# Perceiver attention: key tiles in groups of two, a half-row second score pass, and part of the softmax sums on TensorE

## The diff under test

- TensorE takes the scores of two key tiles (two heads each) as a group: four matmuls with `qhi` on all 128 rows, then four with `qlo` on the 64 rows that hold the head's high part of the key. The product of the two low parts is left out. Then two tiles are weighed, those of the group before; the last group of the first pass is weighed in the second.
- `probs` has four buffers instead of three; `qsq` shares the memory of the fourth.
- VectorE adds 10 of a pass's 12 probability tiles. The last two are summed over partitions straight from `probs` by matmuls with ones, into the bank of the denominators.
- The denominators of the first pass come after the first group of the second pass; on VectorE norms and choice move by one or two tiles.
- The last normalisation of all is done in two halves of the queries, and the output projection of that batch waits for each half alone.

```diff
+NPROB = 4
+KT_DVE = KT0 - 2
...
-            def scores(b, p, j):
-                for h in range(2):
+            def scores_two(b, p, j):
+                pairs = [(jj, h) for jj in (j, j + 1) for h in range(2)]
+                for jj, h in pairs:
                     hh = 2 * p + h
-                    bank = ring.take(pe, ("s", b, p, j, h))
-                    pe.matmul(bank, kstack[:, hh, j * P:(j + 1) * P], qhi[:, hh, :], start=True, stop=False)
-                    pe.matmul(bank, kstack[:, hh, j * P:(j + 1) * P], qlo[:, hh, :],
+                    bank = ring.take(pe, ("s", b, p, jj, h))
+                    pe.matmul(bank, kstack[:, hh, jj * P:(jj + 1) * P], qhi[:, hh, :], start=True, stop=False)
+
+                for jj, h in pairs:
+                    hh, high = 2 * p + h, slice(h * DH0, (h + 1) * DH0)
+                    pe.matmul(ring.bank(("s", b, p, jj, h)), kstack[high, hh, jj * P:(jj + 1) * P], qlo[high, hh, :],
                               start=False, stop=True).then_inc(unit_done, 1)
...
+            def weigh_two(b, p, j):
+                if j < 0:
+                    p, j = p - 1, KT0 + j
+                weigh(b, p, j)
+                weigh(b, p, j + 1)
...
             def denominators(b, p):
                 m = b * NPAIR + p
-                pe.wait_ge(psums_added, KT0 * (m + 1))
                 bank = ring.take(pe, ("den", b, p))
+                for j in range(KT_DVE, KT0):
+                    for h in range(2):
+                        pe.matmul(bank[h * DH0:(h + 1) * DH0, :], ones[:, 0:DH0], probs[:, step(b, p, j) % NPROB, h, :],
+                                  start=(j == KT_DVE), stop=False, skip_group_check=True)
+                pe.wait_ge(psums_added, KT_DVE * (m + 1))
                 for h in range(2):
                     last = pe.matmul(bank[h * DH0:(h + 1) * DH0, :], ones[:, 0:DH0], psums[:, m % 2, h * S:(h + 1) * S],
-                                     start=True, stop=True, skip_group_check=True)
+                                     start=False, stop=True, skip_group_check=True)
...
-                    pe.wait_ge(attn_evacuated, NPAIR * (b + 1))
+                    pe.wait_ge(attn_evacuated, NPAIR * (b + 1) + (i if b == B - 1 else 0))
...
                 for p in range(NPAIR):
-                    for j in range(KT0):
-                        scores(b, p, j)
-                        if j >= 2:
-                            weigh(b, p, j - 2)
+                    for j in range(0, KT0, 2):
+                        scores_two(b, p, j)
+                        if j or p:
+                            weigh_two(b, p, j - 2)
+                        if j == 0 and p == 1:
+                            denominators(b, 0)
...
-                        if j == 3 and p == 1:
-                            denominators(b, 0)
                         if j == 10 and p == 1 and b:
                             ranks(b - 1)
-                    weigh(b, p, KT0 - 2)
-                    weigh(b, p, KT0 - 1)
+                weigh_two(b, 1, KT0 - 2)
                 denominators(b, 1)
...
             def exps(b, p, j):
                 n = step(b, p, j)
-                if n >= 3:
-                    act.wait_ge(pv_done, n - 2)
-                    act.wait_ge(psums_added, n - 2)
+                if n >= NPROB:
+                    act.wait_ge(pv_done, n - NPROB + 1)
+                    wait_summed(n - NPROB)
...
+                if m == B * NPAIR - 1:
+                    dve.wait_ge(pv_done, KT0 * (m + 1))
+                    for i in range(2):
+                        half = slice(i * S // 2, (i + 1) * S // 2)
+                        ins = dve.reciprocal(rden[:, half], ring.bank(key)[:, half])
...
+                        dve.tensor_tensor(attnT[:, p, half], acc_psum[:, m % 2, half], rden[:, half], ALU.mult).then_inc(attn_evacuated, 1)
+                    return
...
                     for j in range(KT0):
-                        add_probs(b, p, j)
+                        if j < KT_DVE:
+                            add_probs(b, p, j)
                         if j == 1 and p == 0 and b:
                             normalize(("h", b - 1))
-                        if j == 10 and p == 0 and b + 1 < B:
+                        if j == 9 and p == 0 and b + 1 < B:
                             normalize(g + 4)
-                        if j == 4 and p == 1:
+                        if j == 2 and p == 1:
                             normalize_attention(b, 0)
-                        if j == 7 and p == 1 and b:
+                        if j == 6 and p == 1 and b:
                             choose(b - 1)
```

More of the change, by code:

```diff
@@ L215, in build @@
         qn = place(at, "qn", [P, TB, D])
-        qsq = place(at, "qsq", [P, TB, D])
         ssq = place(at, "ssq", [P, TB * H0])
@@ L225, in build @@
         lbias = place(at, "lbias", [P, 1])
-        probs = place(at, "probs", [P, 3, 2, S])
+        probs_at = at[0]
+        probs = place(at, "probs", [P, NPROB, 2, S])
+        qsq = nc.alloc_sbuf_tensor_at("qsq", [P, TB, D], F32, offset=probs_at + (NPROB - 1) * 2 * S * 4)
         psums = place(at, "psums", [P, 2, 2 * S])
@@ L597, in weigh @@
                     last = pe.matmul(acc_psum[h * DH0:(h + 1) * DH0, m % 2, :],
-                                     vals[:, j, (2 * p + h) * DH0:(2 * p + h + 1) * DH0], probs[:, n % 3, h, :],
+                                     vals[:, j, (2 * p + h) * DH0:(2 * p + h + 1) * DH0], probs[:, n % NPROB, h, :],
                                      start=(j == 0), stop=(j == KT0 - 1), skip_group_check=True)
                 last.then_inc(pv_done, 1)
+            def weigh_two(b, p, j):
[3 more added lines that the diff above has]
+                weigh(b, p, j + 1)
             def denominators(b, p):
                 m = b * NPAIR + p
-                pe.wait_ge(psums_added, KT0 * (m + 1))
                 bank = ring.take(pe, ("den", b, p))
+                for j in range(KT_DVE, KT0):
[3 more added lines that the diff above has]
+                pe.wait_ge(psums_added, KT_DVE * (m + 1))
                 for h in range(2):
                     last = pe.matmul(bank[h * DH0:(h + 1) * DH0, :], ones[:, 0:DH0], psums[:, m % 2, h * S:(h + 1) * S],
-                                     start=True, stop=True, skip_group_check=True)
+                                     start=False, stop=True, skip_group_check=True)
                 last.then_inc(unit_done, 1)
@@ L1291, in query_high, with wait_summed @@
                     act.activation(qhi[:, h, :], ring.bank(("qT", b, h)), ACT.Copy, scale=gqk[:, :]).then_inc(qhi_ready, 1)
+            def wait_summed(n):
+                m, j = divmod(n, KT0)
+                if j < KT_DVE:
+                    act.wait_ge(psums_added, KT_DVE * m + j + 1)
+                else:
+                    ring.wait_done(act, ("den",) + divmod(m, NPAIR))
             def exps(b, p, j):
                 n = step(b, p, j)
-                if n >= 3:
-                    act.wait_ge(pv_done, n - 2)
-                    act.wait_ge(psums_added, n - 2)
+                if n >= NPROB:
+                    act.wait_ge(pv_done, n - NPROB + 1)
+                    wait_summed(n - NPROB)
                 if p == 0 and j % TB == 0:
@@ L1302, in exps @@
                     ring.wait_done(act, key)
-                    act.activation(probs[:, n % 3, h, :], ring.bank(key), ACT.Exp,
+                    act.activation(probs[:, n % NPROB, h, :], ring.bank(key), ACT.Exp,
                                    bias=lbias[:, :] if j < TB else mbias[:, b, j - TB:j - TB + 1],
@@ L1721, in add_probs @@
                 else:
-                    dve.wait_ge(psums_added, n)
-                src = probs[:, n % 3, :, :].rearrange("p h q -> p (h q)")
+                    dve.wait_ge(psums_added, KT_DVE * m + j)
+                src = probs[:, n % NPROB, :, :].rearrange("p h q -> p (h q)")
                 dst = psums[:, m % 2, :]
@@ L1733, in normalize_attention @@
                 dve.wait_ge(attn_evacuated, m) if m else None
+                if m == B * NPAIR - 1:
[3 more added lines that the diff above has]
+                        ins = dve.reciprocal(rden[:, half], ring.bank(key)[:, half])
+                        if i == 0:
+                            link(ins)
+                        else:
+                            ins.then_inc(ring.evacuated(key), 1)
+                            ring.wait_evacuated(dve, key)
+                        dve.tensor_tensor(attnT[:, p, half], acc_psum[:, m % 2, half], rden[:, half], ALU.mult).then_inc(attn_evacuated, 1)
+                    return
                 dve.reciprocal(rden[:, :], ring.bank(key)).then_inc(ring.evacuated(key), 1)
```

## What the kernel has to compute

```python
xn = layernorm(x, ln_x_g, ln_x_b)
ln = layernorm(latents, ln_l_g, ln_l_b)
q = ln @ W_q
kv = jnp.concatenate([xn @ W_kv, ln @ W_kv], axis=1)
...
qn = rmsnorm(q, q_gamma) * SCALE
kn = rmsnorm(k, k_gamma)
sim = jnp.einsum('bhid,bhjd->bhij', qn, kn)
sim = jnp.where(full_mask[:, None, None, :], sim, neg)
attn = jax.nn.softmax(sim.astype(jnp.float32), axis=-1).astype(sim.dtype)
out = jnp.einsum('bhij,bhjd->bhid', attn, v)
out = out.transpose(0, 2, 1, 3).reshape(b, nl, INNER)
return out @ W_out + b_out
```

## Baseline

| | |
|---|---|
| time, median of 3 | 1001.45 us (1000.7 to 1002.17) |
| time of the profiled execution | 1001.12 us |
| its span | 999.4 us |
| PE busy | 840.0 us (84%) |
| DVE busy | 718.2 us (72%) |
| ACT busy | 468.9 us (47%) |
| chain that ended last, by engine | PE 58%, DVE 27%, ACT 5%, issue 4% |
| mean granted TensorE clock | 0.923 |

### Its profile

One profiled execution on the slowest core, in us unless ns is written; L12 is line 12 of the kernel. 1 busy time (PEld: TensorE's weight loads), 2 busy tenths in 40 slices (PEclk: granted clock), 3 DMA queues, 4 the chain that ended last, 5 costly groups with the idle time before them and its releaser, 6 DMA issues.

```text
span 999.4 us, 13075 instructions
## 1 busy us (share of the span) xinstructions
PE 840.0 (84%) x4098; PEld 579.9 (58%) x4098; DVE 718.2 (72%) x1904; ACT 468.9 (47%) x912; POOL 317.8 (32%) x351
## 2 busy tenths in 40 slices
PE   4899999999999999696997679989966517999990
PEld 2653574357435743475876346657654416888880
DVE  5788788898889777765554756667787976676765
ACT  2366456545654666351333234454523305676760
POOL 1100020012001100445552675243441455666640
PEclk9899999999999999977999799999997657999995
DMA  7000000000000000063996720000000412564617
GB/s 251 22 1 22 0 22 22 22 1 22 22 0 1 1 22 1 1 274 97 312 292 133 252 65 22 1 1 22 13 9 0 161 51 59 188 215 162 240 57 262
DMA packets 47923, 82.89 MB, mean 83 GB/s; under 512 B 5776, under 2 KB 36496, under 8 KB 47600
## 3 DMA queue, kind: packets, MB, share of 16 engines
q1 hardware_dynamic: 39664, 60.15, 17.3%
q0 software_dynamic: 7760, 20.85, 7.1%
q10 hardware_dynamic: 432, 1.05, 0.3%
HBM read 60.14 MB, written 21.89 MB: 82 GB/s over the span
## 4 chain that ended last, share of the span: by engine, by line
PE 58%; DVE 27%; ACT 5%; issue 4%; POOL 3%; DMA 2%; DVEq 0%; SPq 0%; ACTq 0%; POOLq 0%
PE acc_psum L597 7%; PE ring_psum L586 5%; PE ring_psum L962 5%; PE ring_psum L555 4%; PE ring_psum L981 3%; PE ring_psum L587 3%; PE ring_psum L540 3%; PE ring_psum L823 2%; PE ring_psum L761 2%; PE acc_psum L761 2%; DVE rden L1734 2%; PE ring_psum L773 2%; DVE psums L1728 2%; PE ring_psum L842 2%; PE ring_psum L617 2%
## 5 line engine op out<-in xcount | busy, mean ns | idle before, releaser
L1728 DVE TENSOR_TENSOR psums<-psums,probs 128x1024 f32<-128x1024 f32 x88 | 107.8, 1225 | 36.2 <-ACT probs L1303 29.8
L1303 ACT ACTIVATE probs<-ring_psum,mbias,rkey 128x512 f32<-128x512 f32 x128 | 92.5, 776 | 60.4 <-PE ring_psum L587 49.4
L597 PE MATMUL acc_psum<-probs,vals 128*64 128x512 f32 x384 | 102.7, 628 | 0.0
L586 PE MATMUL ring_psum<-qhi,kstack 128*128 128x512 f32 x192 | 85.9, 447 | 11.3 <-DVE rden L1734 7.7
L586 PEld LDWEIGHTS ring_psum<-qhi,kstack 128*128 128x128 f32 x192 | 36.6, 191 | 75.9 <-issue 56.8
L1134 POOL TENSOR_SCALAR rowhot<-iota,rrow 128x128 f16<-128x128 f32 x24 | 13.9, 600 | 198.4 <-DVE rtile L1806 198.4
L587 PE MATMUL ring_psum<-qlo,kstack 128*128 128x512 f32 x192 | 76.4, 398 | 0.0
L1158 POOL DMA_INDIRECT xg<-h_rows,source x47 | 44.5, 946 | 37.8 <-PE ring_psum L753 31.7
L1230 POOL DMA_INDIRECT y_choices<-y,y_to x40 | 40.3, 1009 | 48.1 <-DVE y L2261 40.9
L1217 POOL DMA_INDIRECT xg<-l_rows,source x48 | 49.1, 1022 | 17.7 <-issue 7.6
L1303 ACT ACTIVATE probs<-ring_psum,lbias,rkey 128x512 f32<-128x512 f32 x64 | 44.3, 780 | 21.7 <-PE ring_psum L587 11.6
(11 more groups left out here) (393 smaller groups left out, 2002.0 us busy)
## 6 DMA issues: line engine op xcount, KB each, us to landing
w<-in_w SPq DMA_DIRECT2D x32, 512.0 KB, 5.9
y_rows<-ysb SPq DMA_DIRECT2D x47, 128.0 KB, 4.3
ctx_in<-in_ctx SPq DMA_DIRECT2D x8, 512.0 KB, 3.9
e_gu<-in_e_gu SPq DMA_DIRECT2D x1, 4096.0 KB, 13.5
ctx_t<-in_ctxT SPq DMA_DIRECT2D x8, 512.0 KB
ctx_n<-in_ctx SPq DMA_DIRECT2D x8, 512.0 KB
y_choices<-zeros SPq DMA_DIRECT2D x1, 4096.0 KB, 17.1
y_both<-y_choices SPq DMA_DIRECT2D x16, 256.0 KB, 6.2
```

Source lines behind the costliest of these rows:

```text
L586: pe.matmul(bank, kstack[:, hh, j * P:(j + 1) * P], qhi[:, hh, :], start=True, stop=False)
L597: last = pe.matmul(acc_psum[h * DH0:(h + 1) * DH0, m % 2, :], vals[:, j, (2 * p + h) * DH0:(2 * p + h + 1) * DH0], probs[:, n % 3, h, :], ...
L1303: act.activation(probs[:, n % 3, h, :], ring.bank(key), ACT.Exp, bias=lbias[:, :] if j < TB else mbias[:, b, j - TB:j - TB + 1], scale=rke ...
L1728: dve.tensor_tensor(dst, dst, src, ALU.add).then_inc(psums_added, 1)
```

## On the chip

Slower: a run takes 1.6% more time than it did.

The changed kernel takes 1018.45 us (median of 4, 1017.61 to 1020.03) against 1001.81 us of the kernel before in the same comparison: a ratio of 1.016, with a 95% interval of 1.0138 to 1.0182. It is slower, and the forecast of 980 us went the wrong way.

What follows compares the result with a forecast made beforehand. The prediction took TensorE to set the pace in the attention stage, with VectorE just fitting beside it. It summed 1001 - 35 + 15 - 1 = 980 us, with 968 to 997 in 8 cases of 10.

Steps and rivals of the forecast that it cites:

- a group of two tiles would take 3.57 us instead of 4.30: TensorE, attention stage: high-part matmuls 1.14, half-row low-part matmuls side by side 0.57, weighing two tiles 1.86 us.
- the ones-matmuls over two tiles cost 1.86 us per pass: TensorE, attention stage: summing two probability tiles by matmuls shaped like the weighing adds 15 us in all.
- The saving of 35 us: TensorE, attention stage: 0.365 us saved per tile, over 8 passes of 12 tiles.
- 35 - 15 = 20 in all: TensorE, attention stage: 35 us saved by forming two tiles together, less 15 us for the added ones-matmuls.
- So it just fits, with small stalls where a norm or the expert choice sits between additions: VectorE, batch 1: some 44 us of work against 47 us for TensorE; the fourth probability buffer absorbs part of the stalls.
- Fewer stalls: Counted together with the last norm in halves as 1 us saved.
- The way that the prediction named to the slower side: Attention scores: half-row matmuls run one after another, shape change costs 0.1 us, only 3 us saved, 1013 us; slower: chance 0.11.
- The last norm in halves: Last normalisation, done in two halves: counted together with fewer stalls as 1 us saved.

## Afterwards

### Why the prediction was wrong

The main cause: the change put VectorE's normalisation of a batch's first pass behind an addition that needs probabilities of the next group of two tiles. In the first batch VectorE idled 3.67 us, most of it with the denominators ready. TensorE then stood 3.67 us in each of four batches for the bank that the reciprocal was still reading, and ran near half clock afterwards, for some 3.5 us in the first batch and about twice that in the others. With that one call moved ahead of the addition, and nothing else, the kernel took 988.17 us instead of 1018.45, and 0.9884 of the kernel before; 26.9 of the 30.3 us lie in the attention stages.

- That a group of two tiles would take 3.57 us instead of 4.30 was nearly right: it measured 3.65 in the steady part. The half rows do run side by side (four, started in pairs, in 0.66 us, where four full ones took 1.02). The Trainium skill says in TensorEngine Tiling (Array Packing), Key Properties, that different tiles run matmuls and weight loads in parallel and that a change of the tiling mode drains the engine; the trace agrees with the first by these pairs, and is in line with the second by the block ahead of the change of shape, 1.12 us instead of 1.05.
- That the ones-matmuls over two tiles cost 1.86 us per pass was nearly right: they hold TensorE for 1.7 (86.58 to 88.30 in the first batch), 14 us in all.
- The saving of 35 us was sized too high all the same. The prediction gave all 96 tiles the saving of a tile from the middle of a pass, and the kernel before is cheaper at a pass's ends, where it takes the first scores without weighing between them and weighs the last three tiles together: its second pass of the first batch, without the wait of 1.94 us and the denominators' 0.96 in it, took 24.9 us, 2.08 a tile and not 2.15. What the change is worth on TensorE shows in the first batch's stage, in the kernel before and in the changed one with two VectorE calls moved, this normalisation and the evacuation of the next batch's turned latents, which holds a bank at the start of a pass (from and to, length, PE busy, then the other engines and the clock of TensorE):

```profile
57.88:112.92 55.04, 51.92 (x202) 21.90 (x201) 41.22 (x71) 34.38 (x48) 0.00 (x0) 1.00 0.03 10
...
58.16:108.61 50.45, 49.53 (x218) 20.40 (x217) 36.34 (x69) 33.30 (x48) 0.00 (x0) 1.00 0.04 11
```

At a clock of 1.00 in both, TensorE works 2.4 us less; the forecast had 5.0 a batch, 35 - 15 = 20 in all. By this one batch, as an estimate, the four save 10 us. With those two calls moved the kernel took 985.01 us, 16.4 below the kernel before on the same chip. That this comes near the forecast 980 is in part luck: it also lost the 11.3 us that the kernel before still waited for the reciprocal (7.7) and the turned latents (3.6), for 7.1 us of shorter waits.
- The step that failed was "So it just fits, with small stalls where a norm or the expert choice sits between additions". It compared VectorE's busy time with TensorE's and took the order of the work as harmless. VectorE had time enough: it idled just ahead of the reciprocal. What it lacked was its input, since with two tiles in a group the third addition comes a whole group after the second. The diff moved that normalisation from behind the fifth addition to behind the third, and the prediction did not look at which group that addition waits for. The kernel before already lost 7.7 us to the same wait, 1.9 a batch; the change made it 14.7.
- "Fewer stalls" failed at the start of a pass as well. With four banks opened before any score is closed, the wait for one bank rose from 1.18 to 1.87 us in the first batch, and the first exponential came at 62.26. With the evacuation that holds this bank moved ahead of the key norms it came at 60.18, and the kernel took 1009.45 us, 9.0 less than the changed kernel; by its trace 3.6 us of this lie in the attention stages, 3.5 of them in the first batch.
- The clock was no term of the sum. Behind the first batch's wait for the reciprocal the granted clock was 0.53 and 0.61 in two stretches of 2 us, and a weighing of two tiles took 3.10 us instead of 1.87. Of the 26.9 us that the moved normalisation saved in the attention stages, 14.7 were the wait, and some 10 of the other 12 were slower matmuls in the group right behind it. The Trainium skill describes, in TensorE: Matmul & The Clock Gate, A second HAM failure mode: psum-queue depth-cycling, a kernel that cycles through PSUM banks, idles briefly between groups of matmuls and so has its clock swing between the two levels; this trace shows such a fall, to a clock of 0.53, behind a single bank wait of 3.67 us.
- From the forecast to the result there are 38 us, 980 to 1018. By the estimates here 10 are a saving sized too high, 9 the two waits that grew (7.0 and 2.0), and up to 19 the lower clock of the attention stages (their length times 1 - clock adds up to 5.4 us before and 24.6 after). The last is an upper bound and smaller waits were left out, so the fit is closer than the working deserves.
- The way that the prediction named to the slower side, half rows one after another, did not happen. The time came out slower all the same, 1018.45 against its 1013, by the wait and the clock.
- The last norm in halves did not help where it was meant to, by the trace; no run had it alone. Timeline of the changed kernel, where L1769 writes the attention's halves, L680 turns a part of the shared expert and L635 is the output projection:

```profile
423.22 0.42 DVE L1769 TENSOR_TENSOR attnT<-acc_psum,rden 128x256 f32<-128x256 f32 x1
...
425.35 0.43 DVE L1769 TENSOR_TENSOR attnT<-acc_psum,rden 128x256 f32<-128x256 f32 x1
...
425.59 0.33 PE L680 MATMUL ring_psum<-ident,mid 128*128 128x128 f32 x1 [2.29 <-POOL mid L1165]
...
425.76 5.31 PE L635 MATMUL ring_psum<-wout,attnT 128*128 128x256 f32 x16
```

The first half is ready at 423.64, but in TensorE's order the projection stands behind a matmul that waits for GpSimd until 425.59, and by then the second half is nearly there too.

### What to carry to other kernels

When work is regrouped, go through every call that another engine does between its steps and ask which group its neighbour in program order now waits for: a reader of a shared bank belongs ahead of the first step that needs the next group. Busy times that fit side by side say nothing about this. And price a wait of the matmul engine with the clock behind it: here 14.7 us of waiting went with some 12 us more, about 10 of them in the matmuls right behind the wait. And a price read in the middle of a pass may not hold at its ends.

### What the runs showed of the hardware

- A wait alone does not tell what the clock does. Before the change a wait of 1.9 us in the first batch left the stretches around it at 1.00, and the same wait in the other three batches was followed by means of 0.57, 0.58 and 0.57 over 4 us; after the change, 1.87 us at the start of the first batch's first pass was followed by a mean of 0.50 from 62 to 66 us. What sets the difference stays open.
- Half-row matmuls saved 0.29 us per group of two tiles in the steady part, 14 us over 48 groups, but with full rows the attention stages were only 4.5 us longer; the clock was low for less time there.
